# Decoder layer on one core: blocks staged and split by GpSimd, value bias folded, jobs spread over slots, and routing moved to the causal unit

### Which function is being tuned?

```python
x = x + attn(layernorm(x), W_qkv, b_qkv, W_out, b_out)          # 16 heads of 16, rotary, no mask
z = layernorm(x)
y  = softmax(mask(heads(z@Wq+bq) @ heads(z@Wk+bk).T * 0.25)) @ heads(z@Wv+bv)
y += softmax(heads(z@Wcq+bcq) @ heads(ctx@Wck+bck).T * 0.25) @ heads(ctx@Wcv+bcv)
x = x + y @ Wp + bp
z = layernorm(x)
gate = softmax(z @ Wg); idx = argmax(gate)                      # first come, first served, 256 per expert
x = x + expert_out[idx, loc] * gate[idx] * (loc < 256)          # relu(z@w1[e])@w2[e]
```

### What was edited?

There are five parts.

- Staging. In the units, ScalarE copies each xT, ctxT and B or C projection block whole, as float32, from psM into a staging buffer (`staged`), which frees psM. GpSimd then makes both float16 parts from the buffer. VectorE no longer works on these blocks.
- Value bias. The value bias is folded, once at the start, through the output projection into the output bias. Value blocks are then evicted by ScalarE, one instruction for each half, without a bias.
- Spreading. A job has a list of slots, and its matmuls are divided over them; all slots stand in a table for each form of unit.
- Routing. A finished batch is routed in the B unit two units later; of the C units only the last still routes. zT moves to another part of `shared`.
- Small moves. The output bias of an A unit is added a unit later, and the reciprocal, normalization, load and store slots change.

```diff
+SLOTS_OF = {
...
+    "AA": {"v0": (0, 1), "v1": (2, 3), "xT0": (7,), "xT1": (8,), "proj0": (11, 12), "proj1": (15,), "proj2": (19, 20),
+           "proj3": (22, 23), "out0": (24,), "out1": (26, 27), "ln": (3, 4, 5, 6), "load": (2, 3, 6, 7, 8, 9, 10, 11),
+           "split": (8, 10), "lower": (19, 22, 26, 30), "store": (22, 25, 30, 31), "recip": 7, "norm": 12, "attn": 16, "bias": 0},
...
+    "BB": {"v0": (0,), "v1": (2,), "xT0": (7,), "xT1": (8,), "proj0": (11, 12), "proj1": (12,), "zT0": (14,), "zT1": (15,),
+           "proj2": (16, 17), "logits0": (18,), "proj3": (19,), "count0": (22,), "out0": (24, 25), "out1": (28,),
+           "ln": (1, 2, 4, 6), "load": (1, 2, 3, 6, 6, 8, 9, 10), "split": (9, 10, 12, 13, 17, 20), "store": (14, 15, 19, 20),
+           "recip": 7, "norm": 11, "attn": 16, "route": (9, 10, 12, 13), "chain": (18, 20, 21, 23, 24),
+           "scatter": (27, 27, 28, 28, 29, 30, 31, 31), "back": 8, "out": 14},
...
-        (1, [b for n in range(10, 22, 2) for b in (Body("B", "C", "C", "B", n), Body("C", "B", "B", "C", n + 1, route=True))]),
-        (1, [Body("B", "C", "C", None, 22)]),
+        (1, [b for n in range(10, 22, 2) for b in (Body("B", "C", "C", "B", n, route=n > 10), Body("C", "B", "B", "C", n + 1))]),
+        (1, [Body("B", "C", "C", None, 22, route=True)]),
...
+        def product(out, left, right, ks, part=0, parts=1):
...
+            for k, x, y in steps[len(steps) * part // parts:len(steps) * (part + 1) // parts]:
...
# ScalarE
+                            if name == "xT" and b.n >= 0:
...
+                                nc.scalar.copy(stage_of(b, name, j), psM[:, :]).then_inc(s["staged"], 1)
...
+                            elif name == "v":
+                                nc.scalar.mul(V[:, np_, 2 * j:2 * j + 2, :].rearrange("p t (h c) -> p t h c", h=PAIRS)[:, :, :, HD:3 * HD],
+                                              psM[:, :].rearrange("p (t h c) -> p t h c", t=2, h=PAIRS), 1.0 / WSCALE
+                                              ).then_inc(s["v_out"], 1)
...
-                                    nc.scalar.activation(parts[:, qk, ft, 0, :], psM[:, :], ACT.Identity, bias=bias
-                                                         ).then_inc(s["hi_out"], 1)
+                                    if j > 1:
+                                        act.wait_ge(s["lo_out"], b.at("lo_out", j - 1))
+                                    nc.scalar.activation(stage_of(b, name, j), psM[:, :], ACT.Identity, bias=bias
+                                                         ).then_inc(s["staged"], 1)
# VectorE
-                            nc.vector.scalar_tensor_tensor(
-                                out=parts[:, qk, ft, 1, :], in0=psM[:, :],
...
-                        elif name == "ctxT":
...
-                            for i in range(2):
-                                tt = 2 * j + i
-                                nc.vector.scalar_tensor_tensor(
-                                    out=V[:, np_, tt, :].rearrange("p (h c) -> p h c", h=PAIRS)[:, :, HD:3 * HD],
...
# GpSimd
+            def split(b, name, j):
...
+                pool.wait_ge(s["staged"], b.at("staged", b.staged(name, j)))
...
+                nc.gpsimd.tensor_copy(hi, src).then_inc(s[hi_done], 1)
+                pool.wait_ge(s[hi_done], b.at(hi_done, k))
+                nc.gpsimd.tensor_tensor(lo, src, hi, ALU.subtract).then_inc(s[lo_done], 1)
```

More of the change, by code:

```diff
@@ L169, in jobs @@
     def jobs(self):
-        out = []
+        slots = {**NEGMAX_SLOTS, **self.slots}
+        names = []
         if self.nxt:
-            out += [(0 if self.kind else 2, "v", 0), (2 if self.kind else 4, "v", 1), (29, "negmax", 0)]
+            names += ["v0", "v1", "negmax0"]
         if self.kind:
[L175 to L179, removed]
@@ L184, in jobs @@
         if self.fin:
-            out += [(25 if self.nx2 == "A" else 24, "out", 0), (28, "out", 1)] if self.kind else [(8, "out", 0), (9, "out", 1)]
+            names += ["out0", "out1"]
         if self.route:
-            out += [(19, "zT", 0), (20, "zT", 1), (22, "logits", 0), (25, "count", 0)]
-        return sorted(out, key=lambda j: j[0])
+            names += ["zT0", "zT1", "logits0", "count0"]
+        return sorted((slots[name][-1], name[:-1], int(name[-1]), slots[name][0]) for name in names)
@@ L190, in freed, with bias_slot, staged @@
+    def bias_slot(self, which):
+        return self.ln_steps[3] + 1 if which else self.slots["bias"]
+    def staged(self, name, j):
+        return {"xT": j + 1, "ctxT": 1, "proj": j + 1 + (2 if self.nx2 == "B" else 1)}[name]
     def freed(self, idx):
+        if idx < 0 and self.n < 0:
+            return ("jobs_done" if self.n == -2 else "rope_in"), 0
         if idx < 0:
-            return ("jobs_done" if self.n == -2 else "rope_in" if self.n < 0 else "negmax_rows" if self.kind else "route_dve"), 0
@@ L194, in freed @@
-        _, name, j = self.jobs()[idx]
+            return self.before.freed(len(self.before.jobs()) - 1)[0], 0
+        _, name, j, _ = self.jobs()[idx]
         if name == "proj" and self.n < 0:
             return "rope_in", 1
-        if name == "proj":
-            return ("rope_in" if self.nx2 == "A" else "lo_out"), j + 1
+        if name == "proj" and self.nx2 == "A":
+            return "rope_in", j + 1
+        if self.n >= 0 and name in ("xT", "ctxT", "proj"):
+            return "staged", self.staged(name, j)
@@ L230, in plan @@
         first.ahead = second
+    in_order = [b for _, bodies in blocks for b in bodies]
+    for before, b in zip(in_order, in_order[1:]):
+        b.before = before
     for times, bodies in blocks:
@@ L436, in rope_bufs, with stage_of @@
             return rope_x[:, j % 2, :], rope_s[:, j % 2, :], rope_c[:, j % 2, :]
+        def stage_of(b, name, j):
+            if b.nx2 == "A":
+                return rope_x[:, j, :]
+            return staging[:, (j + 1) % 2 if b.nx2 == "C" and name == "proj" else j % 2, :]
         def swapped(b, j):
@@ L471, in _ @@
             for j, src in enumerate((a["L0_attn_b_qkv"][2 * D:3 * D], a["L0_xattn_bv"], a["L0_xattn_bcv"])):
-                sp.dma_start(bias_v[:, j, :], src.rearrange("(o n) -> o n", o=1).to_broadcast([P, D])).then_inc(bias_in, 16)
+                with nc.allow_non_contiguous_dma("a bias per feature, once"):
+                    sp.dma_start(bias_vT[:, j, :], src.rearrange("(f p) -> p f", p=P)).then_inc(bias_in, 16)
             def load_x(n):
@@ L524, in _ @@
                                      ).then_inc(s["ctx_in"], 16)
-                    for slot, name, g in jobs:
+                    for slot, name, g, _ in jobs:
                         if name == "negmax" and t == slot:
@@ L531, in _ @@
                                              mrows[:, part, :]).then_inc(s[f"negmax_in_{g % 2}"], 16)
-                    for slot, name, j in jobs:
+                    for slot, name, j, _ in jobs:
                         if name == "proj" and b.nx2 == "A" and t == slot:
@@ L744, in _ @@
                         keep_warm(spare_bank(b, t), b.warm_job[t])
-                    for idx, (slot, name, j) in enumerate(jobs):
-                        if slot != t:
+                    for idx, (slot, name, j, first) in enumerate(jobs):
+                        if not first <= t <= slot:
                             continue
+                        part, n_parts = t - first, slot - first + 1
                         if b.n == 24:
@@ L751, in _ @@
                         freed = b.freed(idx - 1)
-                        if not (b.n < 0 and name == "proj" and j) and (b.n != 24 or (name, j) not in (("out", 1), ("zT", 1))):
+                        if part == 0 and not (b.n < 0 and name == "proj" and j) and (b.n != 24 or (name, j) not in (("out", 1), ("zT", 1))):
                             need(pe, s[freed[0]], b.at(*freed))
@@ L766, in _ @@
                             ft, qk = j // 2, j % 2
-                            if j == 0 and b.nx2 != "C":
+                            if part == 0 and j == 0 and b.nx2 != "C":
                                 pe.wait_ge(s["xT_lo"], b.at("xT_lo", 2))
@@ L773, in _ @@
                                 mm = product(psM[:, :], lambda x, k: wc[:, 0, x, ft * P:(ft + 1) * P],
-                                             lambda y, k: ctxT[:, y, :], range(1))
+                                             lambda y, k: ctxT[:, y, :], range(1), part, n_parts)
                             else:
@@ L779, in w @@
                                     return wx[:, 3 if b.nx2 == "C" else qk, x, k, ft * P:(ft + 1) * P]
-                                mm = product(bank, w, lambda y, k: xT[:, y, k, :], range(FT))
+                                mm = product(bank, w, lambda y, k: xT[:, y, k, :], range(FT), part, n_parts)
                         elif name == "v":
-                            for i in range(2):
+                            for i in range(2 * part // n_parts, 2 * (part + 1) // n_parts):
```

(30 more changed lines are left out.)

148 lines of the change are left out of this document (93 added, 55 removed).

### What did one profiled run look like?

How to read it: one execution, slowest core, us unless ns; L and a number is a source line. 1 busy time by engine, 2 the same in 40 slices (tenths; PEclk the granted TensorE clock), 3 DMA queues, 4 the chain that set the end, 5 groups by cost and what they waited for, 6 DMA issues and landing times.

```text
span 1695.7 us, 37710 instructions
## 1 busy us (share of the span) xinstructions
PE 1436.2 (85%) x14591; PEld 650.1 (38%) x14591; DVE 1286.4 (76%) x2628; ACT 1036.8 (61%) x2087; POOL 478.1 (28%) x335
## 2 busy tenths in 40 slices
PE   2388988988988889888888888888888878779997
PEld 1122323322322433424433334334333332249887
DVE  7488788788887787787787877877878768437775
ACT  2257776776677657566576565666755656525553
POOL 4514543453411100212114022121140121125554
PEclk8589999999999999999999999999999999889999
DMA  5423444343223333332233233322332331147771
GB/s 160 125 63 116 137 115 120 104 102 111 76 72 93 89 87 99 105 99 76 67 93 95 59 96 92 93 69 77 96 88 59 82 74 37 41 156 241 267 265 61
DMA packets 119094, 176.20 MB, mean 104 GB/s; under 512 B 25505, under 2 KB 85511, under 8 KB 114312
## 3 DMA queue, kind: packets, MB, share of 16 engines
q1 hardware_dynamic: 110992, 158.89, 32.8%
q0 software_dynamic: 5888, 14.24, 2.6%
q10 hardware_dynamic: 2048, 0.83, 0.2%
HBM read 102.72 MB, written 51.18 MB: 91 GB/s over the span
## 4 chain that ended last, share of the span: by engine, by line
PE 48%; DVE 31%; issue 6%; ACT 6%; DMA 4%; POOL 3%; SPq 1%; POOLq 0%; DVEq 0%; ACTq 0%
DVE negmax L1094 18%; PE psM L415 11%; PE psO L671 9%; PE psS L694 7%; PE psK L415 6%; ACT probs L942 4%; PE psK L725 4%; PE psS L415 4%; DVE V L1208 2%; DMA recipB<-recip_scratch 2%; PE psK L625 2%; PE psM L760 2%; DVE xn L1066 1%; DVE parts L1188 1%; DVE mrows L1195 1%
## 5 line engine op out<-in xcount | busy, mean ns | idle before, releaser
L1094 DVE TENSOR_REDUCE negmax<-psS 128x1 f32<-128x512 f32 (+3 forms) x1536 | 869.5, 613 | 225.9 <-PE psS L694 118.4
L942 ACT ACTIVATE probs<-psK 128x512 f32<-128x512 f32 (+3 forms) x1536 | 754.3, 545 | 375.4 <-PE psK L725 219.0
L671 PE MATMUL psO<-probs,V 128*32 128x256 f32 (+1 forms) x5632 | 442.8, 386 | 25.9 <-ACT U L934 20.4
L694 PE MATMUL psS<-stack 48*128 48x512 f16 (+3 forms) x1536 | 284.1, 366 | 110.2 <-DVE negmax L1094 105.9
L725 PE MATMUL psK<-stack 50*128 50x512 f16 (+3 forms) x1536 | 277.1, 357 | 17.8 <-DMA stack<-mrows 8.9
L694 PEld LDWEIGHTS psS<-stack 48*128 48x128 f16 x1536 | 74.4, 93 | 432.9 <-DVE negmax L1094 356.3
L671 PEld LDWEIGHTS psO<-probs,V 128*32 128x32 f32 x5632 | 113.8, 109 | 214.2 <-issue 131.1
L1364 POOL TENSOR_TENSOR shared<-packed,recipB 128x1024 f32<-128x1024 f32 x8 | 18.9, 2357 | 380.2 <-DMA recipB<-recip_scratch 380.2
L725 PEld LDWEIGHTS psK<-stack 50*128 50x128 f16 x1536 | 76.8, 95 | 46.9 <-ACT probs L942 19.0
L1338 POOL TENSOR_TENSOR rstd<-lnt,minus_half 128x4 f32<-128x4 f32 x24 | 24.7, 1027 | 238.2 <-DVE lnt L1058 238.2
L1444 POOL DMA_INDIRECT out_dram<-stack,put_to x32 | 76.7, 2397 | 17.9 <-issue 9.1
(11 more groups left out here) (180 smaller groups left out, 1945.1 us busy)
## 6 DMA issues: line engine op xcount, KB each, us to landing
spare<-in_L_ffn_w_dram SPq DMA_DIRECT2D x32, 1024.0 KB, 6.2
parts_scratch<-parts SPq DMA_DIRECT2D x192, 128.0 KB
stack<-parts_scratch SPq DMA_DIRECT2D x96, 256.0 KB, 5.1
stack<-parts_scratch SPq DMA_DIRECT2D x96, 128.0 KB, 3.6
packed<-U SPq DMA_DIRECT2D x192, 64.0 KB
recipB<-recip_scratch SPq DMA_DIRECT2D x48, 256.0 KB
shared<-shared SPq DMA_DIRECT2D x48, 128.0 KB, 2.0
probs<-back_scratch POOLq DMA_DIRECT2D x16, 258.0 KB, 3.1
```

The lines of the kernel that those rows point to most:

```text
L671: mm = nc.tensor.matmul(psO[32 * i:32 * i + 32, q0:q1], v_of(par)[:, kt, 2 * g + i % 2 + PAIRS * (i // 2), :], probs[:, (unit + i % 2) % P ...
L694: mm = nc.tensor.matmul(psS[:, banks[hh], 0:n], stack_of(par, 0)[rows, hp, qt * P:(qt + 1) * P], stack_of(par, 1)[rows, hp, 0:n], start=Tr ...
L942: nc.scalar.activation(probs[:, t % P_RING, i, q0:T], psK[:, S_BANKS[t][i], q0:T], ACT.Exp, scale=SM_SCALE / (1 if b.kind == "A" else WSCA ...
L1094: nc.vector.tensor_reduce(negmax[:, g % 2, at:at + 1], psS[:, S_BANKS[u // 2][j], 0:n], AX_X, ALU.max, negate=True).then_inc(s["max_done"], 1)
```

### How long did it take before?

| what | value |
|---|---|
| median of 3 runs (lowest, highest) | 1700.45 us (1697.6, 1704.43) |
| span of the profiled execution | 1695.7 us |
| PE busy | 1436.2 us, 85% |
| DVE busy | 1286.4 us, 76% |
| ACT busy | 1036.8 us, 61% |
| POOL busy | 478.1 us, 28% |
| chain that ended last, by engine | PE 48%, DVE 31%, issue 6%, ACT 6%, DMA 4%, POOL 3% |
| the chain's largest lines | DVE negmax L1094 18%, PE psM L415 11%, PE psO L671 9% |
| granted clock of TensorE in 40 slices | 9 tenths in nearly all, 8 in a few at the start and the end |

### Faster or slower?

Change in run time: -1.4%.

The kernel after takes 1686.47 us (median of five runs, 1671.52 to 1703.47) where the kernel before took 1700.45 us (median of five, 1696.86 to 1705.47). The ratio is 0.9863, with a 95% interval from 0.9826 to 0.9899: faster by some 23 us, or 1.4%; the medians differ by 14 us. The ratio and its interval go by the three fast runs of the five (1671.52, 1678.54 and 1686.47 us), and the profiled execution, with a span of 1699.2 us, is one of the two slow ones. Traces are therefore compared by single units, and times of runs by the medians and by the ratios, each taken against the kernel before as it ran beside that run; both differences are given, as they are 6 to 9 us apart.

A forecast was written before the change was run, and what follows sets the result against it. TensorE was taken as fullest but not full, the rest mostly a loop of scores waiting for PSUM banks that the maxima free; 1.3 us off each of 24 units, 31 us in all, gave 1669 us, range 1638 to 1696 us.

The forecast's parts named there:

- TensorE is the fullest engine, and waits for the maxima: Units: TensorE busy 311.08 of 350 us in A, 49.63 of 57.5 in B; the rest mostly scores waiting for PSUM banks.
- The step from load to time: Units: VectorE's removed work lay between maxima, so on the loop; TensorE's work does not shrink, so only part returns.
- VectorE's lost work returns in part, 31 us in all: 24 units: VectorE sheds some 114 us of low parts and value blocks; 31 us of it comes back as time.
- Spreading the jobs: Units: dividing jobs over slots shortens the stretches in which maxima starve; no size of its own, within the 31 us.
- The 1.3 us forecast for each unit: Each unit: gain under half of the wait for maxima in A, a sixth of TensorE's idle time in B.
- Moving the routing counts nothing: C and B units: routing shifts work from C units to B units; nothing was counted for it.
- Folding the bias costs about a microsecond once: Value bias: folding it costs about a microsecond, paid once.
- GpSimd's work fits and lengthens nothing: B unit: six blocks at two 1156 ns instructions add 14 us beside 14.13; VectorE's 680 ns maxima should not lengthen.
- The strongest way to the other side, splits held behind GpSimd's wait for the reciprocals: 16 B and C units: late projections and stack lose 1.5 us each, about 1720 us; chance of slower 0.12.

### Why was the prediction right in sum, and which of its terms failed?

The prediction was 1669 us in a range of 1638 to 1696 us, on VectorE's relief; 1686.47 us was measured, ratio 0.9863. Direction and range held.

The main cause of the gain is that VectorE lost work that lay between its maxima: with that load put back as idle work, and all else of the change kept, the kernel took 1730.06 us, more than the 1700.45 us of the kernel before. The gain is no larger because the routed B units became 8 to 12 us longer, through steps of VectorE that GpSimd held and a low clock, and because the start became 6 us longer. That the sum fell into the range is partly luck: a gain that was forecast too small and losses that were put at nothing or at a microsecond offset each other. In the profiled executions, from first exp to first exp, the eight A units went from 470.9 to 468.1 us, the eight B units from 438.7 to 498.7, and the eight C units from 456.3 to 397.9.

**TensorE is the fullest engine, and waits for the maxima: right.** Its wait for them fell from 105.9 to 69.4 us over the span. That they are most of its idle time was not shown: the A unit that was read had 2.9 us of such waits, and the A units 6.5 us of idle time each. The step from load to time is borne out by the idle work, and a C unit without routing is now busy with TensorE for 46.93 of 49.50 us.

**VectorE's lost work returns in part, 31 us in all: mis-sized.** With VectorE's load put back as work that nothing waits for, the kernel took 1730.06 us, 44 us more by the medians and 50 us more by the ratios. Spreading the jobs was named in the same term; with no job spread the kernel took 1701.9 us, 15 us more by the medians and 24 us more by the ratios. Each price is that of taking one thing away from the finished kernel, so the two need not add up. Units without routing show both: from first exp to first exp an undisturbed A unit went from 59.0 to 56.9 us, a B unit from 55.0 to 53.9, a C unit from 52.4 to 49.3. The 1.3 us forecast for each unit was too small there for A and C, and near for B.

**Moving the routing counts nothing: this step failed.** Where it moved, a B unit rose from 55.1 to 66.1 us, a C unit fell from 59.3 to 49.5, and the pair went from 114.4 to 115.6 us: the five such pairs took 6 us more in all, though both of their units are lighter on VectorE. The cause was sought first in the kind of unit, and that was wrong: with routing back in the C unit and all else kept the kernel took 1710.44 us, so in this kernel the B unit is the better place, by 24 us by the medians and 32 us by the ratios.

**Folding the bias costs about a microsecond once: mis-sized.** The first exp of the units begins at 99.6 us in place of 93.3 us. The folding puts 3.98 us of VectorE's work before the first maximum, and some 4 us of TensorE's between the scores behind it.

**GpSimd's work fits and lengthens nothing: half right.** It fits: in a B unit without routing its busy time went from 13.54 us to 23.97 us (read with the routing put back in the C units), less than forecast, as the high part takes 0.62 us and not 1.16. The maxima, which read PSUM, stayed at 680 ns. But VectorE's normalizing steps for the routing fell onto GpSimd's product and sum of 2.34 us each, and a pair of steps took 2.86 us for 0.73 in one of these units. TensorE stood still for 2.79 us behind it, and its granted clock then fell to the lower level, for 10 to 14 us in a routed B unit. With only those two steps one slot earlier the kernel took 1669.29 us, 17 us less by the medians and 8 us less by the ratios, whose intervals overlap; the five B units took 59 to 62 us in place of 65 to 67. So the loss in these units is clear, some 5 us each, and its share of the whole time is known only roughly. The 5 us that such a B unit still costs over one without routing are the routing's own work, a 1.47 us stop before the counting, and the low clock after that.

The Trainium skill, in "SBUF — State Buffer", section "Who interferes with whom", has the rule: VectorE and GpSimd share a pair of ports of SBUF as an exclusive lock, taken by a VectorE operation that reads two tensors from SBUF or runs in a two-port mode, as tensor_scalar can, never by tensor_reduce. The traces agree: the tensor_scalar of the normalizing steps was held (2.86 us for a pair that takes 0.73 alone), and with routing in the C units so was the tensor_tensor on the statistics (up to 2.24 us for 0.17), while of the 1536 maxima, which are tensor_reduce, some 600 lay over a GpSimd operation and none was longer. The section says also that the one who issues first keeps the other out; in the held cases here VectorE's record begins after GpSimd's, or within 0.04 us of it.

**The strongest way to the other side, splits held behind GpSimd's wait for the reciprocals: seen in GpSimd's order, but cheap in this kernel.** (1.5 us in 16 units are 24 us, so 1724 us rather than about 1720.) In the routed B unit that was read, GpSimd waited 2.35 us for the reciprocals, and the first split behind them began at 920.59 us, 5.5 us after ScalarE had staged its block; TensorE has no wait of over 0.3 us for a split there. Its stop of 0.78 us before the second projection was for ScalarE's copy. The delay became large only where VectorE had to wait for such a split: with the low parts on VectorE the kernel took 1795.31 us, with VectorE idle 4.30 us in a C unit behind a GpSimd that waited 7.31 us.

**What stays open.** How much of the loss in routed B units is the clock and how much the wait is separated only roughly. With dummy products in the idle stretches the kernel took 1687.78 us, with the low clock still there in most units; between units of that run some 3 us go with 10.2 us of low clock, once a stop of TensorE of 1.4 to 1.9 us is taken off. How the prices of the single parts, 44 us and 15 us against a gain of 14 us by the medians, go together was not worked out: the held steps and the longer start make up part of the difference. Nor was the spread of the kernel's times (1671.52 to 1703.47 us) followed up. In its profiled execution four of the eight A units had a stop of TensorE of 2.8 to 4.9 us before an exponent product or a score, and took 59.1 to 63.1 us where two without one took 57.0 and 57.4; in the kernel before no A unit had a stop of over 1.2 us. Three of the stops stand behind a transfer of the maxima's rows, as in the one where the rows took 7.65 us:

```profile
180.71 7.65 DMA stack<-mrows
188.49 0.58 PE psK L783
```

### What carries over to other kernels?

Work moved from VectorE to GpSimd is not free for VectorE: check each tensor_tensor and tensor_scalar of VectorE that reads and writes SBUF only, however small, for a GpSimd operation beside it, and give it a slot where GpSimd is idle, above all before TensorE needs its result. Price an engine's relief by putting its load back as work that nothing waits for; that is one run, and it parts the load from what the work feeds, though it still shifts the steps behind it in time. When one job is moved between stages, compare the sum of both stages, and look in the new place at what its operations meet there, not only at how full the engines are.

### What did the runs show of the hardware?

VectorE held by GpSimd waits to the end of the whole GpSimd operation, so the loss is set by GpSimd's length and not by VectorE's: operations of 128x4 elements, 0.17 us alone, took up to 2.24 us. The small ones ended 0.02 us after GpSimd's operation, the normalizing steps of 128x256 elements 0.15 us after it. Not every operation in SBUF was held: the statistics of 128x256 elements (0.41 us) and the reciprocals of 128x64 (0.54 us) kept their length beside GpSimd in the kernel after, in 22 and 13 cases. A stop of TensorE of 2.8 us within a stage that was otherwise 85% busy was followed by 6.8 us at the lower of its two clocks, and stops of 1.47 us were followed by 3.4 us more in most of the routed units. A further 3.4 us at the lower clock, some 40 us into four of these units, had no stop of over 0.6 us in the 10 us ahead of it, so the stops don't account for all of it. With dummy products added, five units of the same work took from 60.8 us, with no low clock, to 65.6 us, with 10.2 us of it and a stop of 1.8 us.
